# A selective-scan and mixture-of-experts block: stages laid between the scans, experts run on token lists

### Which function is being tuned?

```python
xn = layernorm(x)
xp = xn @ in_proj_w.T + in_proj_b;  u, v = split(xp, 2)
delta = softplus(u @ delta_proj_w.T);  A = -exp(a_log)          # (1024, 16)
Bmat = (u @ b_proj_w.T + b_proj_b).reshape(B, L, 8, 16)
uc = silu(causal_conv(u, conv_w, conv_b))                        # 4 taps
# for every channel d and state n, along the tokens:
h = exp(delta * A) * h + (delta * uc) * Bmat_of_group(d)
y = sum_n h * c_param
attn = y * silu(v)
shared = swiglu(xn @ w_shared_in) @ w_shared_out
probs = softmax(xn @ w_gate + gate_bias);  top 2 of 8 experts
hid = swiglu(xn @ w1_shared)                                     # one for all experts
routed = sum_e wdense[:, e] * (hid @ w2[e])
out = x + attn + shared + routed
```

### Which lines change?

The program is written anew. A plan made at build time counts in slots, one scan to a slot, 1,024 in all, and lays every other piece of work of this chunk, the next and the one before on a slot of its engine. The rows of a scan are now 32 channels by 4 states, so that delta and delta times u are loaded replicated from DRAM by DMA (rep), and B likewise (brep). The decay is written to PSUM (pA, 3 buffers), GpSimd makes dbu (5 buffers), VectorE scans (h, 8 buffers), and TensorE sums the states with c by four matmuls of 32 columns for each four scans. SiLU is taken as tanh with a VectorE operation. The shared weights are streamed, and those of u, delta and w1 stay in SBUF. The hidden rows go to DRAM; the gate's two choices are written to a list for each expert, and after the last chunk's gate, up to 71 blocks of 128 routed rows are gathered, multiplied by their expert's w2 and added into the output in DRAM by DMA. The output is started by a copy of x, and the sums are accumulated there, each addition after the one before has landed. 18 blocks are laid between scans of the last chunk, 53 behind the last scan.

```diff
-            v.tensor_tensor(dBu[:, j % 2, 0:TC], du[:, gg, :],
-                            pBCb[:, j % 2, :], ALU.mult).then_inc(S.sv_bc, 1)
...
+R_DA = 3
+R_DB = 5
+R_H = 8
+R_REP = 8
+R_PC = 6
+R_BANK = 4
+R_Z = 5
+GS = 24
+NB = NTOK * 2 // 128 + E - 1
+ES = 14
+LROWS = E * NTOK + 1024
+STAGE7 = 128 * 7
+Q0 = -160
+SLOT_US = 1.32
...
+def wanted_items():
+    w = []
+    for c in range(NCH):
+        b = 128 * c
+        for g in range(8):
+            w.append((b + (2, 13, 27, 43, 60, 75, 95, 105)[g], "v", (c, g)))
+        for n in range(16):
+            w.append((b + 16 + 2 * n, "si", (c, n // 2, n % 2)))
+        for i in range(4):
+            w.append((b + 67 + 2.2 * i, "ou", (c, 0, i)))
+            w.append((b + 128 + 3 + 3 * i, "ou", (c, 1, i)))
+    for c in range(NCH):
+        b = 128 * (c - 1)
+        for i in range(4):
+            w.append((b + (1, 3, 10, 12)[i], "xt", (c, i)))
+        for g in range(8):
+            w.append((b + 49 + 1.4 * g, "u", (c, g)))
+            w.append((b + 79 + 1.45 * g, "dl", (c, g)))
+            w.append((b + 93 + 4 * g if c else -24 + 4.8 * g, "cv", (c, g)))
+        w.append((b + 62, "bp", (c,)))
+        w.append((b + 17, "gt", (c,)))
+        w.append((b + 38, "rk", (c,)))
+    room = [q for q in range(78, STAGE7 - 10) if not 74 <= q % 128 < 94]
+    for n in range(16 * NCH):
+        c, r = divmod(n, 16)
+        if c == 0:
+            t = 96 + 2 * n
+        else:
+            first, final = (room.index(132), room.index(804)) if c < 7 else (room.index(804), len(room))
+            t = room[first + ((n - 16) * (final - first) // 96 if c < 7 else r * (final - first) // 16)]
+        w.append((t + 0.3, "hd", (c, r // 4, r // 2 % 2, r % 2)))
+    for e in range(NB):
+        t = STAGE7 + 18 + 6.4 * e
+        if e >= 18:
+            t = NSCAN + 3 + 3.4 * (e - 18)
+        w.append((t, "xe", (e,)))
+        w.append((t + 3.6, "em", (e, 0)))
+        w.append((t + 5.0, "em", (e, 1)))
+    w.sort(key=lambda x: x[0])
+    return w
...
+def exp_of(k):
+    c, si = divmod(k, 128)
+    g, r = divmod(si, 16)
+    ng, j = divmod(r, 4)
+    rr = 32 * c + 4 * g + j
+    if k == 0:
+        sc.wait_ge(S.ac_set, 2)
+    if ng == 0:
+        sc.wait_ge(rps[rr % R_REP], 16 * (rr // R_REP + 1))
+    if k >= R_DA:
+        sc.wait_ge(S.s_scan, k - R_DA + 1)
+    col = (4 * g + j) * 4 + ng
+    sc.activation(pA[:, k % R_DA, :], rep[:, rr % R_REP, 0, :], AF.Exp,
+                  scale=acol[:, col:col + 1]).then_inc(S.s_exp, 1)
...
+def scan_of(k):
+    c, si = divmod(k, 128)
+    if k >= R_H and k % 4 == 0:
+        i = (k - R_H) // 4
+        v.wait_ge(S.pe_y, i + 1)
+        if STT_POS[i] > 0:
+            v.wait_ge(S.po_stt, STT_POS[i])
+    if c % 4 and k % 4 == 0:
+        v.wait_ge(S.po_stt, STT_POS[k // 4 - 32])
+    v.wait_ge(S.s_exp, k + 1)
+    v.wait_ge(S.s_dbu, k + 1)
+    v.tensor_tensor_scan(h[:, k % R_H, :], pA[:, k % R_DA, :], dbu[:, k % R_DB, :],
+                         0.0 if c % 4 == 0 else state[:, si:si + 1],
+                         ALU.mult, ALU.add).then_inc(S.s_scan, 1)
...
+def dbu_of(k):
+    c, si = divmod(k, 128)
+    gg, r = divmod(si, 16)
+    ng, j = divmod(r, 4)
+    rr = 32 * c + 4 * gg + j
+    n = 8 * c + gg
+    if r == 0:
+        g.wait_ge(brs[n % 2], 16 * (n // 2 + 1))
+    if ng == 0:
+        g.wait_ge(rps[rr % R_REP], 16 * (rr // R_REP + 1))
+    if k >= R_DB:
+        g.wait_ge(S.s_scan, k - R_DB + 1)
+    g.tensor_tensor(dbu[:, k % R_DB, :], rep[:, rr % R_REP, 1, :], brep[:, n % 2, ng, :],
+                    ALU.mult).then_inc(S.s_dbu, 1)
...
+def y_of(i):
+    c, r = divmod(i, 32)
+    gg, ng = divmod(r, 4)
+    if i == 0:
+        t.wait_ge(S.po_set, 1)
+    if ng == 0 and i > 0:
+        t.wait_ge(S.dv_z, i // 4)
+    t.wait_ge(S.s_scan, 4 * i + 4)
+    for j in range(4):
+        ins = t.matmul(pY[32 * j:32 * j + 32, :], csel[:, (4 * gg + j) * 4 + ng, :],
+                       h[:, (4 * i + j) % R_H, :], start=(ng == 0), stop=(ng == 3),
+                       skip_group_check=True)
+    ins.then_inc(S.pe_y, 1)
...
+    c, cb = divmod(r, 32)
+    g, j = divmod(cb, 4)
+    if r >= R_REP:
+        pc, pcb = divmod(r - R_REP, 32)
+        kk = 128 * pc + 16 * (pcb // 4) + 12 + pcb % 4
+        s.wait_ge(S.s_exp, kk + 1)
+        s.wait_ge(S.s_dbu, kk + 1)
+    if j == 0:
+        s.wait_ge(dsts[g // 4], 16 * (c + 1))
+        s.wait_ge(uss[(8 * c + g) % 2], 16 * ((8 * c + g) // 2 + 1))
+    src = dud_h[c % 2, 32 * cb:32 * (cb + 1)].rearrange("d a f -> d (a f)")
+    s.dma_start(rep[:, r % R_REP, :, :].rearrange("p a f -> p (a f)"),
+                src.unsqueeze(1).broadcast_to([32, 4, 2 * TC])
+                ).then_inc(rps[r % R_REP], 16)
...
+elif kind == "add":
+    hh, i = key[2:]
+    g.wait_ge(S.ac_ou, 8 * c + 4 * hh + i + 1)
+    g.wait_ge(S.s_xcp, 16 * (c + 1))
+    if ADD_POS[key] > 0:
+        g.wait_ge(S.s_add, 16 * ADD_POS[key])
+    t0 = TC * c + 128 * i
+    g.dma_start(out_h[t0:t0 + 128, TC * hh:TC * (hh + 1)],
+                ost[:, (8 * c + 4 * hh + i) % 2, :], accum_op=ALU.add
+                ).then_inc(S.s_add, 16)
+elif kind == "ent":
+    if c == 0:
+        g.wait_ge(S.dv_et, ES)
+        g.wait_ge(S.sc0, 64 * NCH)
+        g.wait_ge(S.sc1, 64 * NCH)
+    elif c >= 8:
+        g.wait_ge(S.ac_em, 2 * (c - 7))
+        g.wait_ge(S.po_tk, c - 7)
+    g.indirect_dma_start(ent[:, c % 8, :], None, lst_h[:, :], off(eidx[:, c:c + 1])
+                         ).then_inc(ens[c % 8], 16)
+elif kind == "tk":
+    g.wait_ge(ens[c % 8], 16 * (c // 8 + 1))
+    if c >= 8:
+        g.wait_ge(S.s_add, 16 * (ADD_POS[("eadd", c - 8)] + 1))
+        g.wait_ge(gts[c % 2], 16 * ((c - 8) // 2 + 1))
+    g.tensor_copy(toki[:, c % 8:c % 8 + 1], ent[:, c % 8, 1:2]).then_inc(S.po_tk, 1)
+elif kind == "gth":
+    if c == 0:
+        g.wait_ge(S.hs0, 16 * 2 * NCH)
+        g.wait_ge(S.hs1, 16 * 2 * NCH)
+    elif c >= 2:
+        g.wait_ge(S.pe_xe, c - 1)
+    g.wait_ge(S.po_tk, c + 1)
+    g.indirect_dma_start(rows[c % 2], None, hid_h[:, :], off(toki[:, c % 8:c % 8 + 1])
+                         ).then_inc(gts[c % 2], 16)
+elif kind == "w2":
+    if c == 0:
+        g.wait_ge(S.pe_hd, 16 * NCH)
+        g.wait_ge(S.s_w2c, 16 * 32)
+    elif c >= 2:
+        g.wait_ge(S.pe_em, 2 * (c - 1))
+    g.indirect_dma_start(w2s[:, c % 2, :], None, w2b_h[:, :], off(widx[:, c:c + 1]),
+                         bounds_check=w2_rows, oob_is_err=False
+                         ).then_inc(wls[c % 2], 16)
+else:
+    g.wait_ge(S.ac_em, 2 * c + 2)
+    g.wait_ge(S.s_xcp, 16 * NCH)
+    g.wait_ge(S.s_add, 16 * ADD_POS[key])
+    g.indirect_dma_start(out_h[:, :], off(toki[:, c % 8:c % 8 + 1]),
+                         eout[:, c % 2, :], None, compute_op=ALU.add
+                         ).then_inc(S.s_add, 16)
...
+elif kind == "ou":
+    hh, i = key[2:]
+    take_pieces(key)
+    t.wait_ge(S.dv_m, 8 * c + 8)
+    t.wait_ge(S.dv_z, 8 * c + 4 * hh + 4)
+    for kc in range(8):
+        n = PIECE_OF[key][kc // 2]
+        t.matmul(bank, smid[:, kc, 128 * i:128 * (i + 1)],
+                 ring[:, n % R_PC, TC * (kc % 2):TC * (kc % 2 + 1)],
+                 start=(kc == 0), stop=(kc == 7))
+    for g in range(4):
+        n = 8 * c + 4 * hh + g
+        ins = t.matmul(bank[:, 128 * g:128 * (g + 1)],
+                       z[:, n % R_Z, 128 * i:128 * (i + 1)], idf[:],
+                       start=False, stop=True, skip_group_check=True)
+    ins.then_inc(S.pe_ou, 1)
```

More of the change, by code:

```diff
@@ L1 @@
+import math
 import numpy as np
@@ L12 @@
 AX = mybir.AxisListType
+NCORES = 8
 D = 1024
+TC = 512
+NCH = 8
+NTOK = NCH * TC
 NST = 16
@@ L56 @@
[L56 to L94, removed]
@@ L116 @@
[L116 to L133, removed]
+NSCAN = 128 * NCH
@@ new lines, in build_plan, with on_act, on_dve, on_pool @@
+def build_plan():
+    pe, act, dve, pool, sp = [], [], [], [], []
+    done = {}
+    a_at, v_at, p_at = {}, {}, {}
+    free_at = []
+    now = -1000.0
+    def on_act(slot, key):
+        a_at[key] = slot
+        act.append((slot, key))
+        return slot
+    def on_dve(slot, key):
+        v_at[key] = slot
+        dve.append((slot, key))
+        return slot
+    def on_pool(slot, key):
+        p_at[key] = slot
+        pool.append((slot, key))
+        return slot
+    for c in range(NCH):
+        b = 128 * (c - 1)
+        for i in range(4):
+            s = b + (-9, -7, 2, 4)[i]
+            on_dve(s, ("bn", c, i))
+        on_pool(b - 5, ("ln", c, 0))
+        on_pool(b + 6, ("ln", c, 1))
+        for i in range(2):
+            on_act(b - 3 + i, ("xn", c, i))
+    k = 0
+    for want, kind, args in wanted_items():
+        c = args[0]
+        t = want
+        if k >= R_BANK:
+            t = max(t, free_at[k - R_BANK] + 1)
+        if kind == "xt":
+            t = max(t, a_at[("xn",) + args] + 1)
+        elif kind == "u":
+            t = max(t, a_at[("xt", c, 3)] + 1, p_at[("halo", c)])
+        elif kind in ("bp", "dl", "cv"):
```

(270 more changed lines are left out.)

1597 lines of the change are left out of this document (797 added, 800 removed).

### What does the profiler show before the change?

The page is one execution under the profiler, slowest core; times in us unless marked ns, Lnnn a source line. Parts: engine busy times, 40 slices in busy tenths (PEclk is TensorE's granted clock), DMA queues, the critical chain, the costliest instruction groups (busy, mean ns, idle before and its releaser), DMA issues.

```text
span 5189.2 us, 45260 instructions; the slowest of 8 cores (5139.2 to 5189.2 us)
## 1 busy us (share of the span) xinstructions
PE 2806.7 (54%) x10240; PEld 1037.8 (20%) x10240; DVE 3187.6 (61%) x4304; ACT 1671.4 (32%) x2403; POOL 1746.5 (34%) x2319
## 2 busy tenths in 40 slices
PE   0025764556725765457645667258663577455673
PEld 0002221212202221122212222022221222121221
DVE  0014788268863789357872788527884478825886
ACT  0014521353213712255213622137121452225421
POOL 0002544045420634035340544206340264403543
PEclk9997886678857987588866888568775688667885
DMA  9961220212211221112212122012211122121220
GB/s 105 111 96 64 71 92 35 83 48 75 86 42 51 75 75 68 53 55 76 83 35 83 58 75 83 34 51 75 75 68 41 59 75 84 43 77 40 74 85 25
DMA packets 50961, 348.47 MB, mean 67 GB/s; under 512 B 6224, under 2 KB 6480, under 8 KB 16880
## 3 DMA queue, kind: packets, MB, share of 16 engines
q1 hardware_dynamic: 46144, 302.30, 16.7%
q0 software_dynamic: 1488, 34.88, 6.3%
q10 hardware_dynamic: 3072, 8.39, 0.5%
HBM read 363.66 MB, written 51.38 MB: 80 GB/s over the span
## 4 chain that ended last, share of the span: by engine, by line
DVE 30%; PE 25%; issue 16%; POOL 11%; ACT 7%; another core or an unknown queue 7%; DMA 3%; DVEq 1%; POOLq 0%; ACTq 0%; SPq 0%
DVE hsc L816 13%; POOL ysc L847 7%; DVE dBu L811 6%; PE pEG L929 6%; DVE hg L778 4%; DVE uc L718 3%; PE pAB L877 3%; PE pAB L480 3%; PE pFF L480 2%; PE pBCb L594 2%; DVE accb L576 1%; POOL acc L852 1%; POOL state L843 1%; PE pBCb L462 1%
## 5 line engine op out<-in xcount | busy, mean ns | idle before, releaser
L671 ACT ACTIVATE dA<-dlt,A_sb 128x512 f32<-128x512 bf16 x1024 | 737.0, 721 | 1946.9 <-DVE hsc L816 1943.0
L929 PE MATMUL pEG<-hg,ring 128*128 128x512 bf16 x4096 | 1041.2, 413 | 548.9 <-DVE hg L778 390.6
L816 DVE TENSOR_TENSOR_SCAN hsc<-dA,state,dBu 128x512 bf16<-128x512 f32 x768 | 1265.9, 1648 | 82.9 <-DVE dBu L811 3.7
L847 POOL TENSOR_TENSOR ysc<-hsc,ysc 128x512 f32<-128x512 bf16 x960 | 1129.5, 1177 | 0.8 <-issue 0.8
L811 DVE TENSOR_TENSOR dBu<-du,pBCb 128x512 bf16<-128x512 bf16 x1024 | 684.7, 669 | 441.8 <-PE pBCb L948 397.8
L843 POOL CAST state<-hsc 128x1 f32<-128x1 bf16 x1024 | 224.0, 219 | 1707.9 <-DVE hsc L816 1694.5
L929 PEld LDWEIGHTS pEG<-hg,ring 128*128 128x128 bf16 x4096 | 409.1, 104 | 1171.7 <-issue 865.9
L826 POOL TENSOR_TENSOR du<-du,dlt 128x512 bf16<-128x512 bf16 x64 | 73.6, 1149 | 1672.8 <-ACT du L656 1672.8
L948 PE MATMUL pBCb<-b_sb,csel_sb 32*128 32x512 bf16 x1024 | 392.1, 426 | 401.5 <-DVE dBu L811 360.6
L816 DVE TENSOR_TENSOR_SCAN hsc<-dA,dBu 128x512 bf16<-128x512 f32 x256 | 420.5, 1643 | 26.8 <-DVE dBu L811 0.5
L462 PE MATMUL pBCb<-ident,xnp 128*128 128x128 f32 x256 | 94.6, 446 | 581.8 <-DVE xnp L422 558.3
(11 more groups left out here) (94 smaller groups left out, 2980.4 us busy)
## 6 DMA issues: line engine op xcount, KB each, us to landing
ring<-wsbf SPq DMA_DIRECT2D x256, 1024.0 KB, 4.8
wsbf<-wstream POOLq DMA_DIRECT2D x8, 4096.0 KB, 184.3
x_tok<-x SPq DMA_DIRECT2D x8, 2048.0 KB, 8.9
out<-x_tok SPq DMA_DIRECT2D x8, 2048.0 KB, 7.5
csel_sb<-cselbf ACTq DMA_DIRECT2D x64, 128.0 KB, 2.3
cselbf<-csel POOLq DMA_DIRECT2D x1, 1024.0 KB, 336.8
wbp_sb<-wbp POOLq DMA_DIRECT2D x1, 256.0 KB, 335.7
selc_sb<-selc SPq DMA_DIRECT2D x1, 128.0 KB
```

What stands on the lines that cost most here:

```text
L671: sc.activation(dA[:, j % 2, 0:TC], dlt[:, gg, :], AF.Exp, scale=A_sb[:, gg, n:n + 1]).then_inc(S.sa_da, 1)
L816: v.tensor_tensor_scan(hsc[:, j % 2, 0:TC], dA[:, j % 2, 0:TC], dBu[:, j % 2, 0:TC], init, ALU.mult, ALU.add).then_inc(S.sv_sc, 1)
L847: ins = gp.tensor_tensor(ysc[:, gg % 2, :], hsc[:, j % 2, 0:TC], ysc[:, gg % 2, :], ALU.add)
L929: ins = t.matmul(pEG[:, m % 2, :], ring_piece(p_idx)[:, kc, :], hg[:, ii, kc, :], start=first, stop=(ii == 1 and kc == NK - 1))
```

### What were the times without the change?

| what | value |
|---|---|
| time, median of 3 runs | 5161.82 us (5152.07 to 5215.35) |
| span of the profiled execution, slowest core | 5189.2 us |
| VectorE busy | 3187.6 us (61%) |
| TensorE busy | 2806.7 us (54%) |
| GpSimd busy | 1746.5 us (34%) |
| ScalarE busy | 1671.4 us (32%) |
| DMA moved | 348.47 MB, mean 67 GB/s |
| chain that ended last | VectorE 30%, TensorE 25%, issue 16%, GpSimd 11% |
| granted TensorE clock, the two dies | 0.773 and 0.786 |

### Did it help?

New time over old: 0.4988, so faster.

The changed kernel takes 2588.51 us (median, 2572.7 to 2596.88), and the kernel before took 5187.7 us over the same runs: a ratio of 0.4988, 95% interval 0.495 to 0.5027.

What follows compares the result with a forecast made beforehand. It took stage order to bound the old kernel, and the busiest engine, VectorE, plus both ends the new one: 1,840 us scanning + 150 start + 400 tail = 2,390 us, range 2,000 to 2,900 us.

Steps and rivals of the forecast that it cites:

- the order of the work around the scans: Whole kernel before: bound by the order of its stages more than by any engine, with VectorE busy 61% of the span.
- Scanning: Main loop: 1,024 slots at 1.8 us each, some losses included, taken at 1,840 us.
- The start: Ahead of the first scan: only weights of u, B and delta needed, so 150 us in place of about 350.
- The tail: Behind the last scan: 53 expert blocks whose additions land one after another, 400 us in all.
- The price of 7 to 8 us for an addition: Behind the last scan: a 512 KB accumulating store with its gathers, set against 7.5 us for a plain 2 MB store.
- the count: Behind the last scan: 53 expert blocks were taken to add into the output.
- The slot: VectorE's work per scan in the main loop: 1.72 us, raised to 1.8 us with some losses.
- the rest: VectorE's work beside the scan: some 56 PSUM-reading operations, norm and gate, 47 us a chunk, 0.37 us a scan.
- the strongest way to end slower than before: GpSimd, blocked in its queue by DMA landings, holds every scan to over 4.5 us: some 5,300 us; slower given 0.03.
- The scan's price: VectorE's scan: about 1.35 us with the decay in PSUM, between 1.28 (GpSimd still) and 1.70 us (GpSimd beside it).

### Why was the prediction right?

It said that the kernel would halve, from 5,162 to 2,390 us, and 2,588.51 us lies in its range. The main cause is the one that it named, the order of the work around the scans, together with a scan that GpSimd no longer slows: the 1,024 scans with all that lies between them went from 3,236 to 1,890.5 us, the borders without scans from 1,417 us to none, and the start from 483 to 215, against 437 us more at the end. The order alone could not have done it. VectorE had 3,187.6 us of work before, more than the whole new time, and has 1,577.1 now: dBu's 684.7 us went to GpSimd, the scans fell from 1,686.4 to 1,247.9, and the convolution (165.2) and a product for the dense experts (204.6) left it.

**The sum, term by term.** Scanning was taken at 1.8 us a scan, 1,840 us, and took 1,890.5. The start was taken at 150 us, in place of an old one of about 350, and took 214.8; the old one was 483.1. Some 95 us of the new start are one wait, for a store of B that was issued at 90.6 us while the transfers of the shared weights and of w1 were under way. Whether these delayed it was not tried alone. The tail was the largest miss: 400 us were given and 490 taken. The price of 7 to 8 us for an addition was right, 7.9 us in the mean; the count was not. 58 blocks and four additions of the last chunk's output land behind the final scan, 62 and not 53. The three misses are 50, 65 and 90 us, all one way, 205 us in all.

**The slot was right for the wrong split.** I made VectorE the pacer with 1.72 us of work a scan, 1.35 for the scan and 0.37 for the rest, and added 0.08 for losses. Its work was 1.54 us a scan (1577.1 us over 1,024 scans), 1.22 of it the scan, and the other 0.3 us of the 1.85 are mostly waits. That two errors of about 0.2 us nearly cancel was luck. For dbu and state VectorE waits 239 us, in good part because GpSimd's queue stands for additions that have not landed: with two of the additions of the attention and shared part in flight and nothing else changed these waits fell to 109 us, and the kernel took 2501.45 us, 87 us less. The prediction had named this, GpSimd blocked in its own queue by landings, as the strongest way to end slower than before. It was at work, at a small scale.

**The scan's price.** I put it between 1.28 us (GpSimd still) and 1.70 us (GpSimd busy). With the decay in PSUM it does not leave the lower end: 1,251 ns beside GpSimd's work and 1,254 ns apart from it, and moving GpSimd's product away does not shorten it (1,272 ns, where the same scans took 1,267). With the decay put back in SBUF alone (and two rings made a little smaller) it takes 1,864 to 1,900 ns, GpSimd's product grows from 1,249 to 1,607, and the kernel takes 3111.76 us. So one tile's place, with the smaller rings that make room for it, is worth 523 us, the largest single part that was tried. The Trainium skill says it in "SBUF — State Buffer", section "Who interferes with whom": a VectorE instruction with two inputs in SBUF contends with a GpSimd instruction that reads SBUF, and one with at most one such input does not, outside the modes in which VectorE uses two ports. These runs agree, in both directions: 1,900 ns with two, 1,267 with one.

**The other parts, undone alone.** Taking the front stages (norm, projections of u, delta and B, convolution, gate) out from between the scans costs 353 us (2941.53): seven borders of 79 to 96 us, in part paid back by faster loops. A border cost about 200 us in the old program, so the greater part of the 1,417 us went in other ways than by laying the front stages: the front work itself is shorter in time, and the projection of v and the output sums lie elsewhere, which was not taken apart further. Making dbu on VectorE costs 100 us (2688.22), for 412.5 us of work: much of that work fills time in which VectorE waited.

**What was not shown to gain.** The prediction priced the routed experts only by their tail. Cutting the dense experts out of the kernel before saved 415 us (4761.24), at a lower granted TensorE clock and with slower scans, and the tail of blocks by itself is 490 us. With the blocks' additions going to two arrays in DRAM in turn, the kernel takes 2521.2 us, 67 less, so the serial landings are part of that price and not all of it. As it is laid, running the experts for routed rows has not been shown to save time. Nor is it shown to lose: TensorE is busy 1,713.8 us in the changed kernel, and these are the experts' matmuls before and after:

```profile
L929 PE MATMUL pEG<-hg,ring 128*128 128x512 bf16 x4096 | 1041.2, 413 | 548.9 <-DVE hg L778 390.6
L1411 PE MATMUL pG<-w1s,xn 128*128 128x512 bf16 x1136 | 337.2, 462 | 117.2 <-DMA w1s<-w2b,widx 96.5
```

With the dense ones in place of the routed ones it would be busy some 2,420 us, an estimate from these figures, which leaves little of a kernel of 2,588 us. That version was not built.

**What stays open.** The parts undone one by one (523, 353 and 100 us) do not add up to 2,594 and need not: in the kernel before, the waits of dBu for the broadcast of B (397.8 us), the double buffers and the longer border stood together. Deeper rings, replicated loads in place of TensorE's broadcast, and weights kept in SBUF were not tried alone.

### What carries over to other kernels?

Where VectorE and GpSimd run side by side, look for VectorE instructions that read two tiles of SBUF, and put one input in PSUM: compare the same instruction beside an idle and a busy neighbour in the timeline to see what it is worth. A wait for a DMA's landing in the queue of an engine that also feeds the critical path stalls that path, so keep two in flight when the places do not overlap. And before work is cut by routing, take it out of the old kernel: what that saves is a first measure of what the new scheme may cost, for the old order and its waits.

### What did the runs show that was not expected?

GpSimd is slowed too, not VectorE alone: with the decay in SBUF its copy of four columns went from 282 to 783 ns. An addition into DRAM took a median of 5.7 us to land for 256 KB as a plain one and 6.6 us as a scattered one of 128 rows of 4 KB, and issuing the latter held GpSimd 1,620 ns. The product of two bf16 tiles of 512 columns took 403 ns on VectorE and 1,249 on GpSimd.
